# Group norm and star convolution on 8 cores: nine passes per chunk over four tiles of 32 channels, the centre's result left in place

## The diff under test

The 128 channels go into four tiles of 32: tiles 0 to 2 each hold one line (24 channels) and 8 channels of the fourth line, tile 3 the centre. All 128 are stacked by DMA, three copies each; GpSimd issues six transfers an image in place of three. `conv(t)` makes nine passes of four matmuls a chunk: in passes 0 to 4 a line tile reads along its own line, in passes 5 to 8 along the fourth, whose middle tap is done in pass 2; all three kinds of channel are then in one `y_ps` buffer. The second accumulator, its evictions, the copies on GpSimd and the move are gone; the mix is three steps behind instead of seven, waits for VectorE's `y_lo` alone, and has three `out_ps` buffers instead of two.

```diff
+TILES = 4
+WIDE = 32
+SHARE = WIDE - DIR
+CHANNEL = [[CEN + DIR * j + a if a < DIR else CEN + DIR * (LINES - 1) + SHARE * j + a - DIR for a in range(WIDE)]
+           for j in range(TILES - 1)] + [list(range(CEN))]
+PASSES = 9
+OTHER_TAPS = [k for k in range(TAPS) if k != TAPS // 2]
...
-PORT_ROWS = 16
-DIR_COL = [c + c // 3 for c in range(DIR)]
-CEN_ROW = [4 * c + 3 for c in range(CEN)]
+PARTS = [(8, 24), (0, 8), (24, 32)]
...
-YR, OR = 4, 2
-YS, CR = 11, 3
+YR, OR = 4, 3
+YS = 6
...
-MOVE_LAG, MIX_LAG, STORE_LAG = 5, 7, 9
-LAST_LAG = 3
+MIX_LAG, STORE_LAG = 3, 5
...
-        yc_sb = sb("yc_sb", [P, CR, 2, CHUNK], F16)
...
-            for done in (stack_loaded[m % ER], rest_loaded[m % ER]):
-                eng.wait_ge(done, 16 * COPIES * (m // ER + 1))
-        def wait_centre_free(eng, m):
-            wait(eng, yc_made, (NCH * (m - ER + 1) + QUAD - 1) // QUAD)
+            for done, n in ((stack_loaded[m % ER], COPIES), (rest_loaded[m % ER], 2 * COPIES)):
+                eng.wait_ge(done, 16 * n * (m // ER + 1))
...
+            return min(T, max(0, t + 1 - MIX_LAG))
...
+            a, b = PARTS[part]
+            eng.dma_start(stacked[SLOTS * a + copy:SLOTS * (b - 1) + copy + 1:SLOTS, e, :, BASE:BASE + SPAN],
+                          split[SLOTS * a:SLOTS * b, n, copy // 2, 0:SPAN]).then_inc(done, 16)
...
-            def stack_centre(m, k, part):
...
-            def move(t):
...
-            def stack_low(t, made):
...
-            def stack_high(m):
...
+            def stack_rest(m):
+                for copy in range(COPIES):
+                    for part in (1, 2):
+                        stack_copy(pool, m, copy, part, rest_loaded[m % ER])
...
-            for copy in range(COPIES):
-                stack_directions(pool, 0, copy, 1, rest_loaded[0])
+            stack_rest(0)
...
-            def yc_hi(q):
...
-            def yc_lo(q):
...
+            def weight_table(j):
+                diag = tables[:, T_DIAG:T_DIAG + WIDE]
+                diag = bass.AP(tensor=diag.tensor, offset=diag.offset, ap=[diag.ap[0], [0, PASSES], diag.ap[1]])
+                nc.vector.tensor_tensor(conv_w16[:, j, :, :], diag, across(tap_part[:, j, :], WIDE),
+                                        ALU.mult).then_inc(weights_made, 1)
...
-            def directions(t):
+            def conv(t):
                 m, c = divmod(t, NCH)
                 wait_stacked(pe, m)
                 wait(pe, y_lo_made, t + 1 - YR)
-                for k in range(TAPS):
-                    for g in range(LINES):
-                        off = (k - TAPS // 2) * STEPS[g]
+                for k in range(PASSES):
+                    for j in range(TILES):
+                        if j == TILES - 1:
+                            off = (k // 3 - 1) * PITCH + k % 3 - 1
+                        elif k < TAPS:
+                            off = (k - TAPS // 2) * STEPS[j]
+                        else:
+                            off = (OTHER_TAPS[k - TAPS] - TAPS // 2) * STEPS[LINES - 1]
                         mm = nc.tensor.matmul(
-                            y_ps[32 * g:32 * (g + 1), t % YR, 0:ROWS[c] * HW], dir_w16[:, k, :],
-                            rows(stacked[:, m % ER, 1 + g, :], BASE + off + ROW0[c] * PITCH, ROWS[c]),
-                            start=(k == 0), stop=(k == TAPS - 1))
+                            y_ps[WIDE * j:WIDE * (j + 1), t % YR, 0:ROWS[c] * HW], conv_w16[:, j, k, :],
+                            rows(stacked[:, m % ER, j, :], BASE + off + ROW0[c] * PITCH, ROWS[c]),
+                            start=(k == 0), stop=(k == PASSES - 1))
                 mm.then_inc(y_made, 1)
             def mix(t):
                 n = ROWS[t % NCH] * HW
                 wait(pe, added, t + 1 - OR)
-                pe.wait_ge(centre_moved[t % YS], 16 * (t // YS + 1))
+                pe.wait_ge(y_lo_made, t + 1)
...
```

More of the change, by code:

```diff
@@ L50 @@
 CHUNK = max(ROWS) * HW
-QUAD = 4
-CEN_ROWS = 3 * CEN
+TILES = 4
[5 more added lines that the diff above has]
+OTHER_TAPS = [k for k in range(TAPS) if k != TAPS // 2]
 VECTOR_ZEROS = 1
@@ L84 @@
 WARM_UP = 12
-LOW_LAG = 3
 HALVES = [(0, 2), (3, NCH - 1)]
 T_TAPS = 0
-T_PART = T_TAPS + 4 * CEN_TAPS
-T_DIAG = T_PART + 4
-T_MEAN = T_DIAG + 2 * 32
+T_PART = T_TAPS + (TILES + 1) * PASSES
+T_DIAG = T_PART + 2
+T_MEAN = T_DIAG + WIDE
 T_MIX = T_MEAN + P
-M_COLS = P + CEN + DIR
-T_COLS = T_MIX + M_COLS
+T_COLS = T_MIX + P
 def build(nc, x_in, tables_in, out):
@@ L116, in build @@
         split = sb("split", [P, NR, 2, HW * PITCH], F16)
-        stacked = sb("stacked", [P, ER, 1 + LINES, LEN], F16)
+        stacked = sb("stacked", [P, ER, TILES, LEN], F16)
         xn_piece = sb("xn_piece", [P, XN, CHUNK], F32)
         y_sb = sb("y_sb", [P, YS, 2, CHUNK], F16)
-        yc_sb = sb("yc_sb", [P, CR, 2, CHUNK], F16)
         piece_stats = sb("piece_stats", [P, 2, NCH, 6], F32)
@@ L134, in build @@
         tables = sb("tables", [P, T_COLS], F32)
-        mix_rows = tables[:, T_MIX:T_MIX + M_COLS]
+        mix_rows = tables[:, T_MIX:T_MIX + P]
         mix_hi32 = sb("mix_hi32", [P, P], F32)
         mix_w16 = sb("mix_w16", [P, 2, P], F16)
[L138 to L149, removed]
+        tap_max = sb("tap_max", [P, TILES + 1], F32)
+        tap_inv = sb("tap_inv", [P, TILES + 1], F32)
+        mix_max = sb("mix_max", [P, 1], F32)
+        mix_inv = sb("mix_inv", [P, 1], F32)
+        y_scale = sb("y_scale", [P, 1], F32)
+        tap_scaled = sb("tap_scaled", [P, TILES, PASSES], F32)
+        tap_hi16 = sb("tap_hi16", [P, TILES, PASSES], F16)
+        tap_hi32 = sb("tap_hi32", [P, TILES, PASSES], F32)
+        tap_lo32 = sb("tap_lo32", [P, TILES, PASSES], F32)
+        tap_part = sb("tap_part", [P, TILES, PASSES], F32)
+        conv_w16 = sb("conv_w16", [P, TILES, PASSES, WIDE], F16)
         y_ps = ps("y_ps", [P, YR, 512], F32)
-        yc_ps = ps("yc_ps", [P, 512], F32)
         out_ps = ps("out_ps", [P, OR, 512], F32)
@@ L182, in build @@
         rest_loaded = [sem(f"rest_loaded{s}") for s in range(ER)]
[L183 to L190, removed]
         y_made = sem("y_made")
@@ L250, in normalised_step, with stack_copy @@
             return min(t for t in range(-1, T) if normalised(t + 1) >= NCH * (m + 1))
[L254 to L279, removed]
         def mixed_by(t):
-            done = max(0, t + 1 - lag(t))
-            return done - done % 2 if lag(t) == MIX_LAG else done
-        def stack_directions(eng, m, copy, part, done):
+            return min(T, max(0, t + 1 - MIX_LAG))
+        def stack_copy(eng, m, copy, part, done):
             n, e = m % NR, m % ER
@@ L323, in store @@
                 sp.dma_start(half(out_d[m, :, :], h), half(images[:, m % XR, :], h)).then_inc(stored[m % XR][h], 16)
-            def stack_centre(m, k, part):
-                sp.dma_start(stacked[CEN * k:CEN * (k + 1), m, 0, BASE:BASE + SPAN],
-                             split[0:CEN, m, part, 0:SPAN]).then_inc(early_centre[m], 16)
-            def move(t):
[L332 to L337, removed]
             sp.dma_start(tables[:, :], tables_in).then_inc(tables_loaded, 16)
@@ L347, in _ @@
             for copy in range(COPIES):
-                stack_directions(sp, 0, copy, 0, stack_loaded[0])
-            stack_centre(0, 1, 0)
-            stack_centre(0, 2, 1)
+                stack_copy(sp, 0, copy, 0, stack_loaded[0])
             load(3, 1)
@@ L354, in _ @@
             for copy in range(2):
-                stack_directions(sp, 1, copy, 0, stack_loaded[1])
-            for copy in range(2):
-                stack_centre(1, copy, 0)
+                stack_copy(sp, 1, copy, 0, stack_loaded[1])
             load(4, 1)
[L359 to L363, removed]
+            stack_copy(sp, 1, 2, 0, stack_loaded[1])
+            for t in range(T + STORE_LAG):
                 for m in range(2, B):
@@ L367, in _ @@
                         for copy in range(2):
-                            stack_directions(sp, m, copy, 0, stack_loaded[m % ER])
+                            stack_copy(sp, m, copy, 0, stack_loaded[m % ER])
                     if i == 1:
-                        stack_directions(sp, m, 2, 0, stack_loaded[m % ER])
+                        stack_copy(sp, m, 2, 0, stack_loaded[m % ER])
                 for m in range(B - 1):
@@ L393, in _ @@
             for e in (0, 2):
-                blocks = slice(VECTOR_ZEROS if e == ER - 1 else 0, 1 + LINES)
+                blocks = slice(VECTOR_ZEROS if e == ER - 1 else 0, TILES)
                 nc.gpsimd.memset(stacked[:, e, blocks, :].bitcast(U32), 0).then_inc(stack_zeroed[e], 1)
@@ L454, in _ @@
                 if t % NCH == NCH - 1:
[L455 to L463, removed]
+                    stack_rest(t // NCH)
         @block.scalar
@@ L471, in place_free @@
                     wait_stacked(act, m - NR)
[L472 to L475, removed]
             def normalised_chunk(t):
@@ L521, in _ @@
             nothing = bass.AP(tensor=nothing.tensor, offset=nothing.offset,
```

(140 more changed lines are left out.)

7 lines of the change are left out of this document (removed).

## The computation

```python
# x: (128, 128, 48, 48) f32; CEN = 32, DIR = 24; channels: 32 centre, then 4 x 24 (h, v, d1, d2)
def _gn(v, G=32, eps=1e-5): ...                   # groups of 4 channels, mean and variance over channels and pixels
yc  = _dwconv(xc, cen_tensor)                     # depthwise 3 x 3, 9 taps
yh  = _dwconv(xh, dir_tensor[:, None, :])         # 5 taps along a row
yv  = _dwconv(xv, dir_tensor[:, :, None])         # 5 taps along a column
yd1 = _dwconv(xd1, dir_tensor[:, :, None] * eye)  # 5 taps along a diagonal
yd2 = _dwconv(xd2, dir_tensor[:, :, None] * eye[:, ::-1])
out_cen = mix(cen2cen, yc) + mix(par2cen, yh + yv) + mix(dia2cen, yd1 + yd2)
out_dirs = [mix(cen2dir, yc) + mix(dir2dir, t) for t in (yh, yv, yd1, yd2)]
return x + concatenate([out_cen] + out_dirs)      # all of this on _gn(x)
```

## Baseline

| | us |
|---|---|
| median of 3 runs (lowest, highest) | 260.03 (258.11, 260.29) |
| the profiled execution's own time | 257.47 |
| its span on the slowest core | 255.3 |

### Profiler output for the unedited kernel

How to read it: one execution, slowest core, us unless ns; L and a number is a source line. 1 busy time by engine, 2 the same in 40 slices (tenths; PEclk the granted TensorE clock), 3 DMA queues, 4 the chain that set the end, 5 groups by cost and what they waited for, 6 DMA issues and landing times.

```text
span 255.3 us, 7182 instructions; the slowest of 8 cores (248.5 to 255.3 us)
## 1 busy us (share of the span) xinstructions
PE 199.6 (78%) x2636; PEld 104.9 (41%) x2636; DVE 202.8 (79%) x434; ACT 172.4 (68%) x273; POOL 179.5 (70%) x235
## 2 busy tenths in 40 slices
PE   0011968699977699869888969968999999979982
PEld 0010533254545245514445435533565465533430
DVE  6989999789898389876796887996999784763673
ACT  8218677698988198757885876878789998521320
POOL 9609765888998966998486885998599999940000
PEclk9999996599999799979997999999999999997999
DMA  7982799996979898997899697989897859594346
GB/s 139 280 284 97 205 289 243 351 291 213 323 211 313 258 340 256 277 347 213 330 290 316 191 368 254 287 313 290 321 274 271 273 202 298 185 281 152 108 179 229
DMA packets 22241, 66.01 MB, mean 259 GB/s; under 512 B 5536, under 2 KB 9504, under 8 KB 22208
## 3 DMA queue, kind: packets, MB, share of 16 engines
q1 hardware_dynamic: 18368, 58.19, 69.1%
q0 software_dynamic: 3840, 7.38, 11.3%
HBM read 19.09 MB, written 18.87 MB: 149 GB/s over the span
## 4 chain that ended last, share of the span: by engine, by line
PE 32%; DMA 31%; DVE 19%; SPq 7%; issue 4%; ACT 4%; POOL 1%; ACTq 0%; POOLq 0%
DMA y_sb<-yc_sb 16%; PE y_ps L836 15%; DMA out<-images 10%; PE out_ps L848 9%; PE yc_ps L821 6%; DVE piece_stats L578 4%; DMA stacked<-split 3%; DVE tap_max L681 3%; SPq L302 3%; DVE y_sb L656 2%; SPq L336 2%; DVE images L668 2%; DVE yc_sb L661 2%; SPq L319 2%; ACT split L487 1%
## 5 line engine op out<-in xcount | busy, mean ns | idle before, releaser
L836 PE MATMUL y_ps<-stacked,dir_w 128*32 128x480 f16 (+1 forms) x1600 | 100.4, 376 | 2.9 <-issue 2.4
L414 POOL TENSOR_TENSOR split<-xn_piece,split 128x480 f16<-128x480 f32 (+1 forms) x75 | 77.1, 1030 | 28.6 <-ACT split L487 22.0
L502 ACT ACTIVATE y_sb<-y_ps,y_scale 128x480 f16<-128x480 f32 (+1 forms) x80 | 51.2, 641 | 53.7 <-PE y_ps L836 53.4
L848 PE MATMUL out_ps<-y_sb,mix_w 128*128 128x480 f16 (+1 forms) x240 | 57.2, 366 | 20.8 <-DMA y_sb<-yc_sb 19.0
L656 DVE SCALAR_TENSOR_TENSOR y_sb<-y_ps,y_scale,y_sb 128x480 f16<-128x480 f32 (+1 forms) x80 | 54.6, 685 | 20.0 <-ACT y_sb L502 19.9
L836 PEld LDWEIGHTS y_ps<-stacked,dir_w 128*32 128x32 f16 x1600 | 47.0, 99 | 36.7 <-issue 19.3
L487 ACT ACTIVATE split<-images,norm_bias,norm_scale 128x480 f16<-128x480 f32 (+1 forms) x80 | 60.3, 764 | 2.3 <-DVE norm_bias L620 2.3
L668 DVE SCALAR_TENSOR_TENSOR images<-out_ps,images 128x480 f32<-128x480 f32 (+1 forms) x80 | 47.7, 629 | 11.4 <-PE out_ps L848 11.3
L481 ACT ACTIVATE xn_piece<-images,norm_bias,norm_scale 128x480 f32<-128x480 f32 (+1 forms) x73 | 55.7, 764 | 0.5 <-POOL split L414 0.5
L821 PE MATMUL yc_ps<-stacked,cen_w 128*32 128x480 f16 (+1 forms) x720 | 51.8, 381 | 0.4 <-DVE yc_sb L661 0.4
L578 DVE BATCH_NORM_STATS2 piece_stats<-images 128x6 f32<-128x480 f32 (+1 forms) x80 | 49.1, 627 | 1.0 <-DMA images<-x 1.0
(11 more groups left out here) (51 smaller groups left out, 93.2 us busy)
## 6 DMA issues: line engine op xcount, KB each, us to landing
stacked<-split SPq DMA_DIRECT2D x48, 299.8 KB, 6.1
images<-x SPq DMA_DIRECT2D x15, 720.0 KB, 7.0
out<-images SPq DMA_DIRECT2D x15, 720.0 KB, 6.3
stacked<-split POOLq DMA_DIRECT2D x48, 149.9 KB, 5.5
images<-x SPq DMA_DIRECT2D x15, 432.0 KB, 7.2
out<-images SPq DMA_DIRECT2D x15, 432.0 KB, 3.7
y_sb<-yc_sb SPq DMA_DIRECT2D x64, 60.0 KB, 5.4
images<-x SPq DMA_DIRECT2D x2, 480.0 KB, 7.3
```

Of the source, the lines that this page charges most:

```text
L414: nc.gpsimd.tensor_tensor(rows(split[:, m % NR, 1, :], at, ROWS[c]), xn(t).rearrange("p (r w) -> p r w", w=HW), rows(split[:, m % NR, 0, : ...
L502: nc.scalar.activation(y_sb[:, t % YS, 0, 0:n], y_ps[:, t % YR, 0:n], ACT.Identity, scale=y_scale[:, 0:1]).then_inc(y_hi_made, 1)
L836: mm = nc.tensor.matmul(y_ps[32 * g:32 * (g + 1), t % YR, 0:ROWS[c] * HW], dir_w16[:, k, :], rows(stacked[:, m % ER, 1 + g, :], BASE + off ...
L848: mm = nc.tensor.matmul(out_ps[:, t % OR, 0:n], mix_w16[:, w, :], y_sb[:, t % YS, y, 0:n], start=(k == 0), stop=(k == 2))
```

## Expected

TensorE was taken to bound the kernel: first conv at 32.5 us plus 80 chunks of 2.58 us (206 us), 6.5 us of tail, 7.5 us of waits and clock dips, and 4.7 us from span to median: 257.5 us, range 249 to 270.

## Measured

Change in run time: +1.5%.

| | before | after |
|---|---|---|
| median, us (runs) | 260.16 (4) | 262.86 (262.34 to 263.56, 4) |
| ratio, 95% interval | | 1.0146 (1.0079 to 1.0212) |
| the profiled execution's own time | 257.47 | 262.34 |
| its span on the slowest core | 255.3 | 260.5 |

The kernel is 1.5% slower (0.8 to 2.1%), where 257.5 us, about 1% faster, had been forecast; the time lies inside the range of 249 to 270. Ratios leave out disturbed runs (here 269.69 us of the kernel before), which the medians include.

The account below looks back on a forecast made before the run.

Parts of the forecast that it names:

- the 1.75 passes added per chunk: TensorE's conv, each chunk: 7.25 passes become nine at an estimated 0.22 us, +0.39 us a chunk, +31 us over 80 chunks.
- That TensorE would pace the kernel: Whole kernel: TensorE is the resource to watch, its passes and mixes taking 2.58 us a chunk.
- The removed waits, 19.0 us: Middle of the kernel, straight ahead of the mix: waits for the moved centre go, 19.0 us before the change.
- the allowance of 7.5 us for remaining waits and clock dips: Whole span: 7.5 us added to 245.5 for remaining waits and clock dips, giving a span of 253.
- hides part of the longer conv: First image, 25 to 50 us, TensorE busy 18.15 us: supply sets this stretch, so part of the longer conv is hidden.
- the price of a chunk, 2.58 us: Each of 80 chunks on TensorE: nine passes and 3 mixes take 2.58 us, 206 us in all.
- The start: Before the first conv: GpSimd issues three more transfers of 0.56 us, so it starts 1.5 us later, at 32.5 us.
- The tail: After the last conv: 9.6 us from the last directions' start loses the move and keeps about 6.5 us.
- the step from span to time: End of the sum: measured median lies 4.7 us above the profiled span, so span 253 gives 257.5 us.
- The strongest way to slower: DMA engines, already 0.92 busy, carry all 128 stacked channels; if stacks land late, TensorE waits at each image: 272 us.

## Afterwards

### Why the prediction was wrong

The forecast was 257.5 us, slightly faster than the 260 us of before; measured were 262.86 us, 1.5% slower. The main cause is that the kernel, which had been held up by waits, is now paced by TensorE's passes, and that the 1.75 passes added per chunk cost more than the waits had. With seven passes of nine the changed kernel took 240.77 us, 22 us less, so a pass is worth 11 us or a little more and 1.75 of them about 20 us. With the centre's result moved aside, so that the mix no longer waits for it, the kernel before took 245.71 us against 259.52, 14 us less. The difference of those two, about +6 us, has the sign and the order of the measured +2.7 us (3.8 by the ratio). The two effects need not add up, and what makes up the other 3 us was not isolated. They are a balance: two side effects of the edit, told below, cost 6 to 7 us and about 4 us, so by these figures the rest of the change gave back more than 10 us, an estimate.

Point by point:

- That TensorE would pace the kernel was right. Its share of the chain that ended last rose from 32% to 82%.
- The removed waits, 19.0 us, were real: 14 us of them come back when they alone are taken away.
- Two steps failed. The first is the allowance of 7.5 us for remaining waits and clock dips, 4 us too small, with the claim that the first image's stretch from 25 to 50 us "hides part of the longer conv". The trace after has 11.6 us there: 6.95 and 1.20 us of idle time ahead of two images, and 1.7 us twice for chunks at the 1.2 GHz level. The first image's stretch hid nothing: from its first conv to the second image's 20.5 us pass (32.82 to 53.31), where it was 16.3 (31.05 to 47.34). In the changed kernel a small matmul, the third image's group variance, stood behind the first chunk's nine passes. Those ran at the 1.2 GHz level after 5.33 us of idle time and took 3.8 us, where the five passes of before took 1.2 us. ScalarE waited for the variance (7.91 us), GpSimd for ScalarE (7.72 us), and the second image's transfers for GpSimd; TensorE then sat idle 6.95 us and ran the next chunk at 1.2 GHz as well. With only that matmul put ahead of the first conv, the kernel took 256.51 us, ratio 0.9882 against 1.0146, 6 to 7 us less. The stretch then lasted 15.7 us (33.10 to 48.82, core 0), so with this order it does hide the longer conv.
- The second step that failed is the price of a chunk, 2.58 us, which was too low: an image of five chunks takes 13.25 us (141.42 to 154.67 us on TensorE's timeline), 2.65 us a chunk, which is 6 us more over 80 chunks (212 us instead of 206). The added passes were priced well: 0.205 us a pass against 0.22. What the sum left out is that the mixes no longer come in pairs. In the kernel before six mixes in a row followed two chunks' passes; in the changed one three follow each chunk, so TensorE changes more often between 32-column and 128-column matmuls. With the mixes in pairs again the changed kernel took 258.67 us, ratio 0.9991, about 4 us less, and a chunk lasted 2.60 us. The Trainium skill, TensorEngine Tiling (Array Packing), Key Properties, says that changing the tiling mode drains the engine; the trace agrees in that two chunks took 5.18 us with one pair of changes (18 passes 3.86 us, six mixes 1.32 us) and 5.40 us with two (1.99 and 0.71 us, twice).
- Three differences hid part of the miss or made a number right by luck. The start: the first conv was forecast 1.5 us later, at 32.5 us, because GpSimd issues three more transfers; it came at 32.82 us, but GpSimd had issued all six by 25.36 us, 1.0 us sooner than the three of before, and it was the landing that took longer (7.9 us from the last issue's start, while TensorE idled for 5.33 us). The tail: 6.9 us passed from the end of the last conv at 253.61 us to the end of the span, where 6.5 us had been forecast; but the last four mixes, 2.8 us, lie in this tail and stood in the price of the 80 chunks too. And the step from span to time was taken as 4.7 us, the median of before less the span of its profiled run; after the change it was 2.4 us (262.86 less 260.5), which hid another 2.3 us.
- The sum closes with these: from the first conv's start to the last one's end it is 220.8 us in the trace after, which is 80 chunks of 2.65 us less the four mixes, plus the 11.6 us of waits and slow chunks. The forecast had 206 + 7.5 = 213.5.
- The strongest way to slower, stacked channels that land late at each image (272 us), did not come about. They were late at the second image; after it TensorE waited once, for 1.2 us, though the DMA engines were 0.92 to 0.99 busy from 75 to 175 us. With seven passes they moved 376 GB/s from 100 to 125 us, so 320 GB/s was no limit.

So both the wait at the start and the lost pairing were side effects of the edit. Each of them undone alone brings the kernel to or below the time of before; the two together were not tried.

### What to carry to other kernels

When a change takes a wait away by adding work to an engine, price the wait by what comes back when it alone is removed (14 us of 19 here), and the work by at most its full time (1.75 passes of 0.2 us for 80 chunks are 28 us, of which about 20 us were felt). Look at the order of instructions at the start: a tiny matmul whose result other engines need should not stand behind the first long block. Here it cost nothing behind five passes at the full clock, and 6 to 7 us behind nine at half of it. Keep matmuls of one shape together when a block is edited, and look for the line that pairs them; here the pairing was worth 4 us. And when a forecast number comes true, look whether its step did: the start of the first conv matched within 0.3 us by a step that went the other way.

### What the runs showed of the hardware

- A pass of four 32-column matmuls side by side over 480 pixels costs 0.205 us (1.99 less 1.58 us for two), the same as a single 128-column matmul over 480 pixels (0.203 us, from 0.71 us for three and 1.32 us for six). The Trainium skill, TensorE: Matmul & The Clock Gate, Part 1, has back-to-back matmuls of N columns start N / 2.4 GHz + 2.5 ns apart on the full clock, which gives 0.203 us for 480 columns, an estimate from that formula; the trace agrees.
- Going from the one shape to the other and back cost 0.16 to 0.22 us: 0.22 us where nothing else stood between (5.40 less 5.18 us for two chunks), and 0.16 us as the mean of ten chunks (26.50 less 26.01 us for three pairs of changes fewer).
- A busy share of 0.9 to 1.0 of the DMA engines does not mean that they set the pace. At 1.01 they moved 376 GB/s, at 0.99 321 GB/s and at 0.92, in the kernel before, 313 GB/s.
- After 5.33 and 6.95 us of idle time the next nine passes took 3.8 us instead of 2.06, at a granted clock of 0.50, the 1.2 GHz level. After 2.65 us of idle time, in the kernel with the variance first, they took 2.06 us. The length of the idle time alone does not tell which it will be: in the kernel before, ahead of the second image, 2.41 us of idle time on core 5 were followed by 20 matmuls in 2.19 us, and 3.73 us on core 3 by 20 matmuls in 1.21 us.
